# Graph layers by one-hot matrices: attribute sums of two blocks on GpSimd, shared one-hots from set 18

### What is the reference?

```python
def _mp_layer(x, src, dst, edge_attr, W, b):      # twice: 64 -> 128 -> 64 channels
    # self loops with attribute 0 are added to src, dst, edge_attr
    msg = concat([x[dst], x[src], edge_attr]) @ W + b
    return relu(segment_sum(msg, dst, n))         # n = 3125 nodes, 53125 edges, sorted by dst

out = _mp_layer(relu(_mp_layer(x, ..., W1, b1)), ..., W2, b2)
return layernorm(x + log_softmax(out, axis=1))
```

### What does the change do?

GpSimd computes the attribute sums of blocks 0 and 1 (POOL_SUMS = 2) right after its gathers and ahead of its part of the sets, with five compares into a wide tile, one product and seven halving adds for each block. VectorE keeps those of blocks 2 to 4. GpSimd makes one-hots from set 18 on instead of set 12. VectorE copies the column numbers to PSUM before the distances of block 0 rather than just before the first one-hot, and computes the first bias rest after set 5 rather than there.

```diff
-SHARED_FROM = 12
+SHARED_FROM = 18
+POOL_SUMS = 2
...
-        se_junk = tail([Q, J * WD, SLOTS], BF16)
+        se_junk = tail([Q, (J - POOL_SUMS) * WD, SLOTS], BF16)
+        se_mask = tail([Q, WD, SLOTS], FP32)
...
+            def attr_sums(j):
+
+                gp.wait_ge(attrs_in[j], 16)
+                if j:
+                    gp.wait_ge(dist_ready, j)
+                else:
+                    gp.wait_ge(key_ready, 1)
+                done = j * (WD + 7)
+                if j:
+                    gp.wait_ge(se_pool, j)
+                for r in range(WD):
+                    gp.tensor_scalar(se_mask[:, r, :], d_f[:, j, :], float(r), None, ALU.is_equal).then_inc(mask_chain, 1)
+                done += WD
+                gp.wait_ge(mask_chain, done)
+                gp.tensor_tensor(se_mask, se_mask, attrs[:, j:j + 1, :].broadcast_to([Q, WD, SLOTS]), ALU.mult).then_inc(mask_chain, 1)
+                for n in (64, 32, 16, 8, 4, 2):
+                    done += 1
+                    gp.wait_ge(mask_chain, done)
+                    gp.tensor_tensor(se_mask[:, :, 0:n], se_mask[:, :, 0:n], se_mask[:, :, n:2 * n], ALU.add).then_inc(mask_chain, 1)
+                gp.wait_ge(mask_chain, done + 1)
+                ins = gp.tensor_tensor(se_w[:, j, :], se_mask[:, :, 0], se_mask[:, :, 1], ALU.add)
+                ins.then_inc(se_pool, 1)
+
+            for j in range(POOL_SUMS):
+                attr_sums(j)
             for k in range(NSETS):
...
                 offset(j)
+            dve.wait_ge(consts, 7)
+            dve.tensor_copy(iota_bank[:, 0:PAIRS], iota1[:, 0:2 * PAIRS].bitcast(FP32)).then_inc(iota_ready, 1)
+            dve.wait_ge(iota_ready, 1)
...
             rest_of_x(0, 0, XA)
-            bias_rest(0)
-            dve.wait_ge(consts, 7)
-            dve.tensor_copy(iota_bank[:, 0:PAIRS], iota1[:, 0:2 * PAIRS].bitcast(FP32)).then_inc(iota_ready, 1)
-            dve.wait_ge(iota_ready, 1)
             dve.wait_ge(keys_ready, 1)
...
                 onehots(k)
+                if k == 5:
+                    bias_rest(0)
...
-                for j in range(J):
+                for j in range(POOL_SUMS, J):
                     if 0 <= k - SUM_SET[j] < WD:
                         attr_sums(j, k - SUM_SET[j], k - SUM_SET[j] + 1)
...
-                    act.wait_ge(last_ready, done + 1 - SHARED_FROM)
+                    if done >= SHARED_FROM:
+                        act.wait_ge(last_ready, done + 1 - SHARED_FROM)
...
                 for j in range(J):
-                    sp.wait_ge(se_ready, (j + 1) * WD)
+                    if j < POOL_SUMS:
+                        sp.wait_ge(se_pool, j + 1)
+                    else:
+                        sp.wait_ge(se_ready, (j + 1 - POOL_SUMS) * WD)
```

More of the change, by code:

```diff
@@ L321, in gnn @@
         sech = sem("se_chain")
+        mask_chain = sem("mask_chain")
+        se_pool = sem("se_pool")
         se_parts = sem("se_parts")
@@ L544, in attr_sums @@
                 for r in range(r0, r1):
-                    dve.scalar_tensor_tensor(out=se_junk[:, j * WD + r, :], in0=d_f[:, j, :], scalar=float(r),
+                    dve.scalar_tensor_tensor(out=se_junk[:, (j - POOL_SUMS) * WD + r, :], in0=d_f[:, j, :], scalar=float(r),
                                              in1=attrs[:, j, :], op0=ALU.is_equal, op1=ALU.mult,
```

### Where does the old version spend its time?

The page is one execution under the profiler, slowest core; times in us unless marked ns, Lnnn a source line. Parts: engine busy times, 40 slices in busy tenths (PEclk is TensorE's granted clock), DMA queues, the critical chain, the costliest instruction groups (busy, mean ns, idle before and its releaser), DMA issues.

```text
span 194.9 us, 5220 instructions
## 1 busy us (share of the span) xinstructions
PE 174.7 (90%) x2051; PEld 158.9 (82%) x2051; DVE 159.4 (82%) x398; ACT 121.5 (62%) x243; POOL 99.2 (51%) x192
## 2 busy tenths in 40 slices
PE   7687587998799999999899999999999999999940
PEld 2233486997799898989799989899999999999940
DVE  1999999999879987979989969736519969889773
ACT  3436896997888999999989999974311102022201
POOL 6488705994998979778968999600000000000000
PEclk9879999999999999999999999999999999999995
DMA  1335100001000000000000000000000010101000
GB/s 44 111 93 142 45 17 0 7 0 4 2 4 1 4 1 3 0 4 2 0 4 4 3 3 0 0 3 3 0 0 3 5 40 0 42 7 24 20 23 21
DMA packets 9032, 3.35 MB, mean 17 GB/s; under 512 B 8240, under 2 KB 8557, under 8 KB 9007
## 3 DMA queue, kind: packets, MB, share of 16 engines
q1 hardware_dynamic: 8207, 2.08, 5.1%
q0 software_dynamic: 800, 0.93, 2.0%
HBM read 2.18 MB, written 0.81 MB: 15 GB/s over the span
## 4 chain that ended last, share of the span: by engine, by line
PE 56%; DVE 19%; ACT 13%; DMA 7%; issue 2%; POOL 1%; ACTq 0%; DVEq 0%
PE pset L1101 18%; PE acc L1055 14%; DVE oh L558 11%; PE acc L1101 8%; PE pset L1037 8%; ACT adj L881 7%; PE epb L1084 3%; PE epb L1095 3%; DMA adj<-in_edges,adj 2%; DMA adj<-in_dst 2%; ACT u L896 2%; DMA se<-se_scratch 2%; DVE x L575 1%; DVE adj L570 1%; DMA se_scratch<-adj 1%
## 5 line engine op out<-in xcount | busy, mean ns | idle before, releaser
L881 ACT ACTIVATE adj<-pset 125x1000 bf16<-125x1000 f32 (+7 forms) x100 | 80.4, 841 | 8.4 <-PE pset L1037 6.3
L432 POOL TENSOR_SCALAR oh<-iota,keys 128x125 bf16<-128x125 bf16 x132 | 77.5, 608 | 13.4 <-PE pset L1037 12.2
L558 DVE TENSOR_TENSOR oh<-iota_bank,keys 128x1764 bf16<-128x1764 bf16 (+4 forms) x81 | 83.3, 1055 | 0.3 <-PE pset L1037 0.2
L1055 PE MATMUL acc<-x,adj 125*125 125x195 bf16 x625 | 66.8, 249 | 1.3 <-ACT adj L881 1.0
L1055 PEld LDWEIGHTS acc<-x,adj 125*125 125x125 bf16 x625 | 55.7, 137 | 2.2 <-ACT adj L881 1.4
L1037 PE MATMUL pset<-oh 128*128 128x125 bf16 x625 | 47.7, 218 | 7.2 <-DVE oh L558 5.1
L1037 PEld LDWEIGHTS pset<-oh 128*128 128x128 bf16 x625 | 39.2, 97 | 10.5 <-ACT adj L881 5.4
L1101 PE MATMUL pset<-z,adj 125*125 125x192 bf16 x425 | 36.8, 246 | 0.0
L1101 PEld LDWEIGHTS pset<-z,adj 125*125 125x125 bf16 x425 | 35.5, 136 | 0.1
L968 ACT ACTIVATE x<-x 125x192 f32<-125x192 f32 (+2 forms) x6 | 2.6, 428 | 32.4 <-DVE x L708 32.4
L590 DVE TENSOR_REDUCE u<-acc 125x65 f32<-125x195 f32 x25 | 9.0, 359 | 12.0 <-PE acc L1055 11.2
(11 more groups left out here) (125 smaller groups left out, 154.3 us busy)
## 6 DMA issues: line engine op xcount, KB each, us to landing
x_nat<-in_x_tiles SPq DMA_DIRECT2D x1, 406.2 KB
x_nat<-in_x_tiles SPq DMA_DIRECT2D x1, 375.0 KB
out<-x SPq DMA_DIRECT2D x2, 187.5 KB
out<-x SPq DMA_DIRECT2D x3, 93.8 KB
adj<-in_dst SPq DMA_DIRECT2D x1, 208.5 KB
bw<-adj SPq DMA_DIRECT2D x9, 1.0 KB
out<-x SPq DMA_DIRECT2D x1, 125.0 KB
adj<-in_edges,adj POOLq DMA_INDIRECT x5, 5.7
```

Of the source, the lines that this page charges most:

```text
L432: ins = gp.tensor_scalar(oh[k % 3][:, OWN, side, 0:Q], iota1[:, 0:Q], keys[:, place(k * SET + OWN), side, 0:1], None, ALU.is_equal)
L558: ins = dve.tensor_tensor(out=oh[k % 3][:, at_w:at_w + m, :, 0:2 * PAIRS].rearrange("p w t (q e) -> p (w t) q e", e=2), in0=iota_p.unsquee ...
L881: ins = act.activation(adj4[0:Q, g, :, i * WD:(i + n) * WD].rearrange("p h (w e) -> p h w e", e=WD), rows[:, w - k * SET:w - k * SET + n, ...
L1055: ins = pe.matmul(acc[g % 2][0:Q, 0:XW], adj4[0:Q, g, h, :], x3[:, h, :], start=(h == 0), stop=(h == G - 1))
```

### How long did it take before?

| | us |
|---|---|
| median of three runs | 197.44 |
| profiled execution | 196.95, span 194.9 |
| TensorE busy (matmul) | 174.7 (90%) |
| VectorE busy | 159.4 (82%) |
| ScalarE busy | 121.5 (62%) |
| GpSimd busy | 99.2 (51%) |

### Did it help?

Change in run time: -0.26%.

The changed kernel takes 196.86 us (median of 22 runs, 196.59 to 197.25) where the kernel before takes 197.26 us (median of 22, 196.7 to 198.81). The ratio is 0.9974, with a 95% interval of 0.9962 to 0.9986: faster, but by 0.4 to 0.5 us and not by the 1.6 us that were forecast. The gain is about a quarter to a third of that.

A forecast was written before the change was run, and what follows sets the result against it. The prediction took VectorE to bound the kernel from 15 to 53 us, with TensorE 95 to 100% busy from 60 us on. Its terms summed as 197.4 - 1.1 - 0.5 = 195.8 us, range 194.2 to 198.8.

The forecast's parts named there:

- VectorE bounds the kernel from 15 to 53 us: From 15 to 53 us VectorE, never idle there, sets the pace: one-hots of eight windows take 1.14 us a set.
- GpSimd needs 6 to 7.5 us a block and is done by 36 to 38.5 us: GpSimd, free at 23.5 us, finishes both blocks' sums before set 18, wanted at about 40.5 us.
- The slower case, 10 us a block and TensorE waiting: GpSimd reaches set 18 near 44 us, TensorE waits 3 to 4 us, and the time is about 199 us.
- The wait at set 24 vanishes, -1.1 us: At set 24, block 0's sums leave some 10 us earlier, so GpSimd's 2.54 us and TensorE's 1.13 us waits vanish.
- The first one-hot starts earlier by 0.25 us: VectorE's first one-hot, at 14.96 us behind bias rest and column copy, can start 0.25 us earlier.
- Until set 20 the terms on VectorE come to about nothing: On VectorE, 0.25 us earlier start, bias rest +0.29, whole sets +0.9 and five sums -1.0 us about cancel.
- The six whole sets: Sets 12 to 17 become whole ones on VectorE, 6 x 0.15 = +0.9 us.
- the five sums: Of ten sums of about 0.20 us leaving VectorE, five lie before set 21: -1.0 us.
- The bias rest: Moved from ahead of VectorE's first one-hot, it returns at set 5 and costs +0.29 us there.
- Part of TensorE's other waits go and the later five sums add a little, -0.5 us: Part of TensorE's 0.8 us of waits between 46 and 49 us goes; five later sums add a little: -0.5 us.

### Why was the prediction right in direction and wrong in size?

The main cause of the measured gain: GpSimd no longer waits for the sums of block 0 at set 24, where it splits them ahead of its one-hot. Before, GpSimd waited 2.54 us for them and TensorE then stood 1.13 us for that one-hot. Moving that wait out of the way in the kernel before, by splitting the sums ahead of set 26 and nothing else, took 0.6 us off (196.63 against 197.22 us). Putting all sums back on VectorE in the changed kernel made TensorE's wait 1.64 us and the time 198.20 us. The main cause of the missing part: GpSimd's sums slow VectorE's small operations. With them left out the kernel took 196.34 us instead of 196.86 us, and each of these operations had its old length again.

Point by point, each step of the forecast and what came of it:

- VectorE bounds the kernel from 15 to 53 us: right. When it was 0.58 us earlier, without GpSimd's sums, the whole kernel was 0.52 us faster.
- GpSimd needs 6 to 7.5 us a block and is done by 36 to 38.5 us: a little low, it took 8.0 and 7.6 us and was done at 39.2 us. This cost nothing, as it then waited 0.26 us for TensorE. The slower case, 10 us a block and TensorE waiting, did not come.
- The wait at set 24 vanishes, -1.1 us: it vanished, but 0.27 us came back at once. ScalarE's list has the keys of block 2 and the scaled rows, 1.34 us from 50.21 to 51.55 us, ahead of its copy of set 24. Before, these ran while TensorE waited for GpSimd; afterwards TensorE waits for the copy behind them. The term was mis-sized by these 0.27 us.
- The first one-hot starts earlier by 0.25 us: in the profile 0.13 us (14.83 against 14.96 us), although the transfer of the destinations, which all this waits for, landed 0.25 us later in that execution. How much of this the move earned can't be told from one profile each: with GpSimd's sums left out the same list began its one-hots at 14.93 us, and with all sums on VectorE at 15.09 us.
- Until set 20 the terms on VectorE come to about nothing: this is the step that failed. VectorE was 1.05 us late at set 19 (42.16 against 41.11 us) and still 0.49 us at set 22. Without GpSimd's sums the balance came out: with these left out, set 22 came at 45.25 us, where it was 45.24 us before. Its terms were off singly. The six whole sets cost 0.13 us each (1.11 against 0.98 us) and not 0.15 us, and the five sums gave back 1.1 us. The bias rest cost 0.44 us and not the forecast 0.29 us: in the run without GpSimd's sums the one-hot before it began at 22.31 us and the one behind it at 23.86 us, 1.55 us apart, where one-hots in a row begin 1.11 us apart (four of 1.21 us take 4.55 us together, as each begins some 0.09 us before the last has ended). What was missing is the slowing of VectorE by GpSimd, 0.58 us over the stretch. The prediction asked only whether GpSimd would be ready in time, and not what its operations do to VectorE, which was the engine that set the time.
- Part of TensorE's other waits go and the later five sums add a little, -0.5 us: nothing came of it. The 0.38 us ahead of set 22 went, but only because TensorE came there later; the set itself started 0.49 us later than before. The 0.42 us ahead of set 23 was VectorE's, which has three key sums there, and stayed at 0.42 us. The later sums, at sets 24 to 28, left an engine that had idle time.

So the steps give: of the forecast gain of 1.6 us, 0.3 us go for the new wait on ScalarE, 0.6 us for the slowed VectorE and most of the 0.5 us of other waits, which leaves a gain of some 0.2 to 0.4 us. The medians show 0.4 us.

The slowing has a pattern. It hits short operations of VectorE on fp32 operands in SBUF that start while GpSimd is at work: the bias rest, which reads two, went from 0.29 to 0.54 and 0.36 us, the key tiles from 0.23 to 0.34 us. With the first bias rest put back ahead of the one-hots, the second took 0.84 us and the key tiles 0.51 us; that kernel took 196.80 us, the same as the changed one. The kernel before has some of it already: its later key tiles, at 44.56 us beside GpSimd's one-hots, took 0.37 us. The one-hots, which read the column numbers from PSUM and the keys from SBUF, are untouched: 1.195 us on average between 23 and 45 us beside GpSimd's sums, and 1.201 us without them. In one case both ends can be followed: GpSimd's first compare ran from 23.41 to 24.01 us and VectorE's bias rest from 23.44 to 23.98 us. Where VectorE came first, it was GpSimd that lost time. VectorE's subtraction over 125x832 numbers, two SBUF inputs too, kept its 1.02 us, and the compare that began 0.43 us behind it took 0.97 us instead of about 0.54 us:

```profile
25.14 1.02 DVE L607 TENSOR_TENSOR x<-adj,x 125x832 bf16<-125x832 f32 x1
25.57 0.97 POOL L451 TENSOR_SCALAR adj<-adj 125x128 f32<-125x128 f32 x1
```

The Trainium skill, "SBUF — State Buffer", section "SBUF: two separate sides", says that VectorE and GpSimd share a pair of ports by an exclusive lock, which VectorE needs when it has two SBUF inputs (against an instruction of GpSimd that reads SBUF) or runs in a 2-port mode, and that the later one waits for the whole instruction. In kind the traces agree: for the bias rest, for the one-hots and for the compare above. In size not always: a VectorE operation with two SBUF inputs that began at 31.69 us, 0.09 us behind a compare of 0.53 us, took 0.34 us instead of 0.28 us and ended 0.10 us before the compare did, so it didn't wait for the whole of it. That the key tiles, with one input, run in such a mode is not shown by any run here.

### What carries over to other kernels?

Before work is moved to an idle engine, look for the wait it is to remove and ask whether moving the consumer does it: here one changed set number, that of the split on GpSimd, gave as much as the new code did (196.63 against 196.86 us). Work given to GpSimd isn't free for VectorE; count the operations of VectorE on SBUF operands that will run beside it, above all where VectorE sets the pace. And a removed wait is worth only what the next engine in line allows: see what else stands in its list that used to be hidden by the wait.

### What did the runs show of the hardware that was not expected?

- A VectorE subtraction of 64x128 fp32 took 0.29 us alone and up to 0.84 us beside GpSimd's wide adds. The add over 125x320 numbers itself took 0.87 us at most.
- The loss goes both ways: of GpSimd's ten compares in the changed kernel one took 0.97 us, beside VectorE's subtraction over 125x832 numbers, and the others 0.52 to 0.65 us. With the first bias rest back ahead of the one-hots, one took 1.38 us beside the same subtraction.
- GpSimd took 1.55 us for a product of two fp32 operands over 640 numbers. The Trainium skill, "GPSIMD Engine Reference", section "3.1 Elementwise — side-by-side cycle accounting", has 4497 ns for an add over 2048; an estimate in proportion is 1.41 us, near the trace, which has a product in place of the add. The six adds over 320 down to 10 numbers took 2.88 us together, and the last, over 5 numbers, 0.20 us. If each of the seven carries those 0.20 us as a start, an estimate, that is 1.4 of the 3.1 us of a block's adds.
